# A fourth scatter accumulator, with its addition on GpSimd, in a graph layer with a mixer and experts

## The edit

From the 64th scatter on, four accumulators are taken in turn. The fourth one's zeros are written during quads 4 to 8 of the edge stage (a quad is four tiles). In the node stage each pair loads four accumulators, so that the ring of loads has three slots of four blocks where it had five slots of three, with one slot loaded ahead where there were two. GpSimd adds the fourth block to the second, and VectorE waits for that and makes its two additions as before.

```diff
-N_ACC = 3
+N_ACC = 4
-EARLY = (0, 16)
+EARLY = (0, 16, 64)
-SUM_RING = 5
-SUM_EARLY = 2
+SUM_RING = 3
+SUM_EARLY = 1
@@ sync_edges
-            for n in range(3 + G, 5 * N_ACC):
+            for n in range(3 + G, 15):
                 fill(n)
...
                 window(q + 3)
+                if 4 <= q < 9:
+                    fill(11 + q)
@@ vector_nodes
-                e.wait_ge(s_accl[u % SUM_RING], 16 * N_ACC * (u // SUM_RING + 1))
+                e.wait_ge(s_accg, u + 1)
                 e.tensor_tensor(sums[:, 0, 0:n * D], sums[:, 0, 0:n * D], sums[:, 2, 0:n * D], ALU.add).then_inc(s_accs, 1)
@@ gpsimd_nodes
+            for u in range(pairs):
+                n = len(in_pair(u))
+                sums = accs[:, u % SUM_RING]
+                e.wait_ge(s_accl[u % SUM_RING], 16 * N_ACC * (u // SUM_RING + 1))
+                e.tensor_tensor(sums[:, 1, 0:n * D], sums[:, 1, 0:n * D], sums[:, 3, 0:n * D], ALU.add).then_inc(s_accg, 1)
             e.wait_ge(s_once, NODE_SCALE)
```

More of the change, by code:

```diff
@@ L1515, in gps_layer @@
         s_accs, s_accp, s_newT, s_o1p, s_o1 = sem("accs"), sem("accp"), sem("newT"), sem("o1p"), sem("o1")
-        s_once = sem("once")
+        s_once, s_accg = sem("once"), sem("accg")
         NODE_VARIANCE, NODE_SCALE, NODE_BIAS, NODE_CHOICES, NODE_EXPERTS, NODE_SLOTS = range(1, 7)
```

## What the kernel has to compute

```python
xn = _layernorm(x)
gathered = edge_weight[:, None] * xn[dst]             # _L0_gnn_ref(xn, src, dst, edge_weight, ...)
new_x = segment_sum(gathered, src, num_segments=6250) # rows = src
out1 = new_x @ hamilton1
out1 = tanh(batchnorm(out1))
x = x + out1 @ hamilton2 + mix(xn)                    # mixer: linear attention and a gelu product
x = x + experts(layernorm(x))                         # 8 experts, the best 2 of each row
```

## The kernel as it stood

| | |
|---|---|
| time, median of 3 | 2150.36 us (2147.8 to 2155.89) |
| profiled execution | 2156.68 us, span 2155.4 us |
| busy PE / DVE / ACT / POOL | 83% / 73% / 52% / 57% |
| GpSimd's scatters (L1216) | 566, 902.9 us busy |
| DMA traffic | 373.54 MB, mean 173 GB/s |

### Its profile

One profiled execution on the slowest core, in us unless ns is written; L12 is line 12 of the kernel. 1 busy time (PEld: TensorE's weight loads), 2 busy tenths in 40 slices (PEclk: granted clock), 3 DMA queues, 4 the chain that ended last, 5 costly groups with the idle time before them and its releaser, 6 DMA issues. The chain is left out here.

```text
span 2155.4 us, 36218 instructions
## 1 busy us (share of the span) xinstructions
PE 1799.6 (83%) x10577; PEld 1514.4 (70%) x10577; DVE 1576.7 (73%) x5163; ACT 1119.2 (52%) x2255; POOL 1231.5 (57%) x799
## 2 busy tenths in 40 slices
PE   3989898687878888887988728826999999999999
PEld 3956666466666665656766514613999999999998
DVE  5666576787787877784433129798888989988897
ACT  2544454222224242423322202848898989998997
POOL 1457788687777878887777840001444444454443
PEclk7599999798889998998999859965999999999999
DMA  9868877677778787878888777352787878878785
GB/s 316 297 150 152 151 107 102 99 125 106 111 111 168 112 173 115 174 102 186 160 165 150 115 159 244 103 194 80 215 235 223 246 228 234 247 229 231 230 242 148
DMA packets 324271, 373.54 MB, mean 173 GB/s; under 512 B 36518, under 2 KB 284025, under 8 KB 324063
## 3 DMA queue, kind: packets, MB, share of 16 engines
q1 hardware_dynamic: 193660, 235.27, 35.7%
q0 software_dynamic: 101664, 101.02, 34.9%
q10 hardware_dynamic: 28738, 34.82, 5.2%
HBM read 225.25 MB, written 146.72 MB: 173 GB/s over the span
## 5 line engine op out<-in xcount | busy, mean ns | idle before, releaser
L1216 POOL DMA_INDIRECT acc_dram<-third x566 | 902.9, 1595 | 270.0 <-issue 142.0
L2179 POOL DMA_INDIRECT out<-node,small x105 | 176.9, 1685 | 334.8 <-DVE node L2109 245.3
L608 PE MATMUL bank<-work,third 128*128 128x256 f32 x1132 | 310.4, 418 | 41.0 <-ACT third L1170 40.9
L2032 PE MATMUL bank<-up_parts 128*128 128x256 f32 (+1 forms) x2688 | 331.7, 283 | 3.4 <-DVE up_parts L2063 3.4
L2032 PEld LDWEIGHTS bank<-up_parts 128*128 128x128 f32 x2688 | 326.3, 193 | 5.0 <-DVE up_parts L2063 5.0
L2045 PE MATMUL bank<-down_parts 128*128 128x256 f32 x2520 | 315.4, 284 | 0.0
L1170 ACT ACTIVATE third<-bank 128x512 f32<-128x512 f32 x283 | 168.1, 597 | 266.2 <-DMA acc_dram<-third 199.2
L2045 PEld LDWEIGHTS bank<-down_parts 128*128 128x128 f32 x2520 | 305.3, 191 | 0.0
L608 PEld LDWEIGHTS bank<-work,third 128*128 128x128 f32 x1132 | 227.0, 213 | 82.4 <-ACT third L1170 40.6
L1160 ACT ACTIVATE third<-bank 128x512 f32<-128x512 f32 (+1 forms) x142 | 84.7, 597 | 354.7 <-PE bank L597 350.1
L526 PE MATMUL bank<-turned 128*128 128x245 f32 (+2 forms) x432 | 145.9, 440 | 86.3 <-DVE turned L864 84.0
(11 more groups left out here) (307 smaller groups left out, 2919.9 us busy)
## 6 DMA issues: line engine op xcount, KB each, us to landing
turned<-in_w_up SPq DMA_DIRECT2D x56, 1024.0 KB, 5.3
turned<-in_w_down SPq DMA_DIRECT2D x56, 1024.0 KB
acc_dram<-fixed SPq DMA_DIRECT2D x15, 1280.0 KB, 10.2
work<-xn_dram SPq DMA_DIRECT2D x146, 128.0 KB, 3.2
work<-acc_dram SPq DMA_DIRECT2D x72, 256.0 KB, 4.5
work<-src_dram SPq DMA_DIRECT2D x141, 128.0 KB, 4.0
at_dram<-turned ACTq DMA_DIRECT2D x48, 256.0 KB, 4.0
work<-at_dram ACTq DMA_DIRECT2D x24, 512.0 KB, 4.7
```

The costliest lines, as they stand in the source:

```text
L608: k = e.matmul(bank[3 + h][:, (u - t) * D:(u - t + 1) * D], B[:, u % (2 * QUAD), :], win[:, q % 3, :], start=True, stop=True)
L1216: e.indirect_dma_start(acc_dram[i], bass.IndirectOffsetOnAxis(put_i[:, t:t + 1], 0), M[:, t % (ROW_QUADS * QUAD), :], None, compute_op=ALU ...
L2032: k = e.matmul(ps, W1s[:, 2 * b + wp, q, h * P:(h + 1) * P], xTs[:, 2 * b + xp, q, 0:w], start=(q == 0 and (wp, xp) == TERMS[0]), stop=(q ...
L2179: e.indirect_dma_start(out, bass.IndirectOffsetOnAxis(slot_i[:, n:n + 1], 0), yb[:, i % 2, c, :], None, bounds_check=N - 1, oob_is_err=Fal ...
```

## Forecast, written ahead of the run

GpSimd's 566 scatters were taken to bound the edge stage, and loads the node stage after the change. 2150 - 15 + 3 + 22 = 2160 us, less a little for producers running ahead: 2158 us, range 2136 to 2180.

## Measured

Slower: a run takes 1.3% more time than it did.

| | before | after |
|---|---|---|
| time, median of 4 runs | 2153.12 us | 2180.35 us (2173.02 to 2184.89) |
| ratio | | 1.0131, 95% interval 1.0102 to 1.016 |
| profiled execution | span 2155.4 us | span 2183.6 us |
| last scatter issued | 1265.8 us | 1263.0 us |
| first load of the node stage to the first tanh | 1269.5 to 1355.5 us: 86.0 us | 1266.8 to 1383.5 us: 116.7 us |

What follows compares the result with a forecast made beforehand.

Steps and rivals of the forecast that it cites:

- the node stage: Node stage: turns from VectorE to the loads and has fewer slots; 22 pairs at 1.0 us more each, 22 us lost.
- the zeros of the fourth accumulator: Edge stage: five extra fills move 6.5 MB while the DMA engines are 0.73 to 0.85 busy, costing 3 us.
- the ring's 1.0 us a pair: Node stage: three slots, a cycle of 10 to 12 us, 3.4 to 4 us a pair; 1.0 us more taken for 22 pairs.
- The price of the bytes: Node stage loads: a quarter of the pair's new 1.05 MB is extra, giving 3.0 to 3.5 us a pair.
- GpSimd's addition: Node stage: one GpSimd addition per pair, about 1.1 us, counted as part of a slot's cycle.
- The gain of the fourth accumulator: Edge stage: 21 us of accumulator waits can go, part returning as waits for ScalarE and VectorE; 15 us gained.
- a fourth accumulator can remove only waits for an accumulator: Edge stage, GpSimd: only waits for an accumulator's previous scatter can go, 37.2 us in 53 cases after 240 us.
- the floor that the prediction had worked out: Edge stage, GpSimd: a scatter takes 1.553 us and 0.30 us to the next, so 1.86 us at least.
- the other side: Strongest way to faster: loads keep 347 GB/s, node stage loses 8 us, scatters shed 21 us; about 2125 us, faster 0.17.

## Afterwards

### Why the prediction was wrong

The direction was right: the node stage pays more than the edge stage gains. The prediction of 2158 us, with a range up to 2180, was too low all the same; the kernel took 2180.35 us, 28 us more than before by the ratio, where 8 had been forecast. Two terms of its sum were mis-sized, the node stage (9 us too low) and the zeros of the fourth accumulator (10 us too low); together they are nearly all of the 20 us that were missing.

**The main cause: the node stage, put at 22 us, cost 31.** From the first load to the first tanh it went from 86.0 to 116.7 us. Two parts were told apart by giving the changed kernel five slots again:

| change to the node stage | first load to first tanh | ratio to the kernel before |
|---|---|---|
| three accumulators loaded, five slots, edge stage of the changed kernel | 86.7 us | 0.9985 |
| four accumulators, five slots | 97.9 us | 1.0051 |
| four accumulators, three slots (the changed kernel) | 116.7 us | 1.0131 |

So the fourth block's bytes cost 11 us by the traces (14 by the ratios: 0.0066 of 2156 us), and the ring of three costs 19 us (17 by the ratios). The ring is the largest single cost. With three slots, one of them loaded ahead, put into the kernel before, no byte is added, and that kernel was already 13 us slower by the ratio, 7 us by the traces.

**The first failed step is the ring's 1.0 us a pair.** The prediction had 10 to 12 us for a slot's round and 3.4 to 4 us a pair, and then took 1.0 us a pair over 2.585 for 22 pairs, the lower part of that. The pairs went at 3.82 us over 24 steps, 29 us more than before; a slot's round took 10.0 to 13.7 us, 11.5 on average. What the round left out is the wait for TensorE: in its program the transposes that free a slot stand behind the first product at every second pair, and that product takes 3.60 to 6.1 us. In one round followed in the trace, a finished sum waited 3.4 us for them and the slot took 13.6 us; the average wait over all rounds was 0.9 us. With five slots, where TensorE's granted clock from 1300 to 1350 us was 1.00 instead of 0.83 and the product took 3.60 us each time, the same wait averaged 0.4 us. An estimate from these numbers, not a run: without the 0.9 us a round of 10.7 us would give 3.55 us a pair, about what the prediction took. The price of the bytes was sized well: 3.0 to 3.5 us a pair from the loads' rates, and 3.01 us with five slots, where the loads ran at 348 GB/s throughout. GpSimd's addition, put at 1.1 us, took 1.26 us and was no limit with five slots, where it waited 1.74 us of every 3.01 for loads; in the ring of three it is part of the round, and no run takes it out there. The Trainium skill, "DMA: Bandwidth & Descriptors", Specifications, lists about 358 GB/s as the limit of HBM for one core; the loads with five slots stayed 3% under it, at 348, while one later slice of the kernel before reached 378.

**The second failed step is the zeros of the fourth accumulator, put at 3 us: they cost 13.** Writing them alone, to a tensor that nothing reads, made the kernel before 1.0062 times as long, and its last scatter came 14 us later. The prediction reasoned from DMA engines that are 0.73 to 0.85 busy, as if 6.5 MB would mostly fit in the rest. While the zeros pass, scatters are waited for longer and rows come free late: ScalarE waited 20.0 us for landed scatters from 150 to 215 us where it had waited 7.1, and GpSimd issued 20 scatters from 150 to 200 us instead of 24. Loads for the producers landed later as well (those of the source numbers after 6.5 us instead of 4.8, from 150 to 215 us), and no run tells the two delays apart. That the crowding with other stores in that place was to blame proved false: one piece every six quads, at 273 to 489 us, cost the same (1.0058). A share under 1.0 was no free room. Why the scatters do not catch up later is not settled by a run; the traces show only that they don't: from 1050 to 1200 us both kernels with the zeros alone issue 73 scatters, as many as the kernel before.

**The gain of the fourth accumulator, put at 15 us, was about 17,** the difference of two runs: four accumulators with their zeros and the node stage of before 0.9985, the zeros alone 1.0062. The intervals of the two leave some 11 to 22 us. The size was right, but partly by luck, as the step behind it was not: the prediction held that a fourth accumulator can remove only waits for an accumulator. Those fell from 37.2 to 11.8 us, but the waits for VectorE rose by 19 us, and from 250 to 500 us no more scatters were issued than before (124 against 126). Most of the time comes from 1050 to 1200 us, when the producers run ahead: 81 scatters instead of 73, and 79 and 80 in the two other kernels with four accumulators. That is one in 1.85 us, the floor that the prediction had worked out for a scatter with the gap behind it. GpSimd's count in that stretch (busy, count, granted clock, DMA share, GB/s), its waits and those of ScalarE, of before and of the changed kernel:

```profile
1050.00:1200.00 150.00, 116.20 (x73) 0.92 0.85 155
...
POOL acc_dram L1216 <- ACT third L1170: 16.6, 16, 2.5
...
POOL acc_dram L1216 <- DMA acc_dram<-third: 1.7, 5, 0.4
...
ACT third L1170 <- DMA acc_dram<-third: 111.2, 36, 5.5
```

```profile
1050.00:1200.00 150.00, 124.17 (x81) 0.98 0.92 179
...
POOL acc_dram L1216 <- DMA acc_dram<-third: 3.6, 7, 1.2
POOL acc_dram L1216 <- ACT third L1170: 1.2, 4, 0.3
...
ACT third L1170 <- DMA acc_dram<-third: 84.5, 32, 5.3
```

What vanished there is the wait for ScalarE, which itself waited for scatters to land (111.2 us before, 84.5 after, in that stretch).

The account by the ratios: -16.6 us for the fourth accumulator, +13.4 us for its zeros, +14.2 us for its loads, +17.2 us for the ring of three: +28.2 us. Each is the difference of two kernels told of here, so they add up by construction, and each is uncertain by 5 to 7 us. The sum that the prediction gave for the other side was slightly off by itself: 2150 less 21 and half of 39.4, plus 8 and 3, is about 2120 us, not 2125; the forecast does not use it.

### What to carry to other kernels

Where more bytes per step are bought with fewer slots, price the slot's whole round, and include the work that stands in front on the engine that frees it: the ring of three cost more here than the bytes did (17 to 19 us against 11 to 14). A busy share of about 0.75 on the DMA engines was not a quarter of free bandwidth for a stage whose own small transfers are waited for: 6.5 MB of zeros cost two thirds of the 19 us that they take at 348 GB/s. Removing a wait can pay elsewhere than in the row where it is booked: count work done per stretch, scatters here, and not only waits.

### What the runs showed of the hardware

That 6.5 MB of stores cost 12 to 13 us in either place, with the DMA 0.77 busy or 0.74, was not expected. With five slots ahead, loads in pieces of 256 KB from one queue held 348 GB/s for some 60 us, where the kernel before, bound by VectorE (47.55 us busy of 50), moved 296 to 325 from 1298 us on. The slices give both the digit 9, which stands for 0.9 or more; the windows of 1285 to 1335 us tell them apart, with a share of 0.97 at 308 GB/s before and of 1.09 at 348 with five slots.
